# Moving the output products within a chunk of expert attention, and tying each spread of routing weights to its product

## The edit

The output products of chunk c-1 are spaced over chunk c from 2.6 us of planned time on, where they were spaced from 1.1 us on. Each `bc` gets a place of its own, 2.4 us of planned time ahead of its `og`. After the last chunk the products are spaced over 10 us by the same functions.

```diff
 PV_LAG = 2
-BC_AHEAD = 2
-OUT_FROM = 1.1
+OUT_FROM = 2.6
+BC_AHEAD = 2.4
...
 def outputs(c):
 
-    events = []
-    for g in range(E // 2 + BC_AHEAD):
-        events += [("bc", c, g)] if g < E // 2 else []
-        events += [("og", c, g - BC_AHEAD)] if g >= BC_AHEAD else []
+    events = [("og", c, g) for g in range(E // 2)]
     return events[:-2] + [("sum", c, 0)] + events[-2:]
+
+
+def with_spreads(placed):
+
+    return placed + [(at - BC_AHEAD, ("bc", *e[1:])) for at, e in placed if e[0] == "og"]
...
-        placed = spaced(main, 0.0, total) + spaced(out, OUT_FROM, total) + [(0.0, ("rw", c, 0))]
+        placed = spaced(main, 0.0, total) + with_spreads(spaced(out, OUT_FROM, total)) + [(0.0, ("rw", c, 0))]
...
-    order += outputs(CHUNKS - 1)
+    last = with_spreads(spaced(outputs(CHUNKS - 1), 0.0, 10.0))
+    order += [e for _, e in sorted(last, key=lambda p: p[0])]
```

## The computation

```python
rw = _gating(hidden_states, sim_matrix, gates)          # routing weights, (b, t, 16)
q = einsum('bte,bted->btd', rw, einsum('btc,ecd->bted', hidden_states, q_proj))
k = ...   # the same with k_proj
v = ...   # the same with v_proj
scores = einsum('bqd,bkd->bqk', q, k) * scale           # head size 64
scores = where(causal, scores, -inf)
attn = einsum('bqk,bkd->bqd', softmax(scores, axis=-1), v)
mixed = attn[:, :, None, :] * rw[..., None]
return einsum('bted,edc->btc', mixed, o_proj)
```

## Where the time went without the edit

| | us |
|---|---|
| median of 3 runs (1128.2 to 1137.13) | 1129.75 |
| the profiled execution: its own time | 1129.84 |
| its span in the profile | 1127.8 |
| TensorE matmuls, busy | 940.0 (83%) |
| VectorE, busy | 765.6 (68%) |
| ScalarE, busy | 491.5 (44%) |
| GpSimd, busy | 336.6 (30%) |

### Profiler output for the unedited kernel

How to read it: one execution, slowest core, us unless ns; L and a number is a source line. 1 busy time by engine, 2 the same in 40 slices (tenths; PEclk the granted TensorE clock), 3 DMA queues, 4 the chain that set the end, 5 groups by cost and what they waited for, 6 DMA issues and landing times.

```text
span 1127.8 us, 15323 instructions
## 1 busy us (share of the span) xinstructions
PE 940.0 (83%) x5062; PEld 742.8 (66%) x5062; DVE 765.6 (68%) x2145; ACT 491.5 (44%) x1060; POOL 336.6 (30%) x358
## 2 busy tenths in 40 slices
PE   1828763738799999899989987979999999999994
PEld 1526532525589999766566655769999856666664
DVE  4476749576778989766366715769898966456623
ACT  2436573426544555533434235535554543333330
POOL 1525550325656766400000002137676500000000
PEclk9968876868989999899999998989999989999998
DMA  6000000000000000042232220000000032223223
GB/s 209 1 0 1 1 1 0 1 0 1 0 1 1 1 1 1 3 143 70 72 96 85 71 72 1 1 1 2 1 1 2 1 119 82 67 85 97 71 72 94
DMA packets 27326, 43.06 MB, mean 38 GB/s; under 512 B 4976, under 2 KB 9072, under 8 KB 26992
## 3 DMA queue, kind: packets, MB, share of 16 engines
q1 hardware_dynamic: 27248, 42.09, 11.9%
HBM read 39.45 MB, written 2.62 MB: 37 GB/s over the span
## 4 chain that ended last, share of the span: by engine, by line
PE 70%; DVE 16%; issue 7%; ACT 5%; POOL 1%; DMA 0%; DVEq 0%; ACTq 0%
PE PS L729 22%; PE PS L847 11%; PE PS L820 10%; PE PS L784 3%; PE PS L808 2%; PE PS L809 2%; PE PS L624 2%; PE PS L711 2%; PE PS L654 2%; DVE X L1666 2%; PE PS L829 1%; PE PS L575 1%; DVE xn L1347 1%; PE PS L580 1%; PE PS L639 1%
## 5 line engine op out<-in xcount | busy, mean ns | idle before, releaser
L1121 ACT ACTIVATE prod<-PS,gate_s 128x192 f32<-128x192 f32 x384 | 140.5, 418 | 124.9 <-PE PS L729 120.4
L1590 DVE SCALAR_TENSOR_TENSOR acc<-PS,gate_s,acc 128x192 f32<-128x192 f32 x512 | 188.0, 406 | 7.1 <-PE PS L729 5.5
L729 PE MATMUL PS<-wqkv_h,xt_h 128*128 128x384 f32 x512 | 181.3, 354 | 2.1 <-ACT prod L1121 2.0
L729 PE MATMUL PS<-wqkv_l,xt_h 128*128 128x384 f32 x512 | 174.0, 340 | 0.0
L729 PE MATMUL PS<-wqkv_h,xt_l 128*128 128x384 f32 x512 | 174.0, 340 | 0.0
L1162 ACT ACTIVATE p_t<-PS 128x512 f32<-128x512 f32 (+3 forms) x160 | 83.7, 531 | 184.2 <-PE PS L811 110.7
L847 PEld LDWEIGHTS PS<-late,mx_s 128*128 128x128 f32 x1024 | 131.5, 195 | 49.0 <-issue 23.5
L847 PE MATMUL PS<-late,mx_s 128*128 128x128 f32 x1024 | 139.1, 282 | 20.9 <-DVE mx_s L1658 14.3
L820 PE MATMUL PS<-p_t,qkv 128*65 128x512 f32 (+3 forms) x320 | 143.6, 534 | 0.0
L1626 DVE TENSOR_REDUCE row_max<-PS 128x1 f32<-128x512 f32 (+3 forms) x160 | 93.4, 608 | 52.7 <-PE PS L784 36.1
L729 PEld LDWEIGHTS PS<-wqkv_h,xt_h 128*128 128x128 f32 x512 | 97.3, 190 | 11.8 <-DVE acc L1590 3.7
(11 more groups left out here) (241 smaller groups left out, 1689.7 us busy)
## 6 DMA issues: line engine op xcount, KB each, us to landing
mx_s<-spread SPq DMA_DIRECT2D x256, 128.0 KB, 2.9
out_dram<-X SPq DMA_DIRECT2D x1, 2048.0 KB, 8.7
raw<-wqkv_dram SPq DMA_DIRECT2D x1, 1536.0 KB, 6.3
late<-late_dram SPq DMA_DIRECT2D x1, 1024.5 KB, 8.5
early<-early_dram SPq DMA_DIRECT2D x1, 745.5 KB, 4.2
spread<-rw_t SPq DMA_DIRECT2D x16, 32.0 KB, 1.6
raw<-split_dram SPq DMA_DIRECT2D x1, 384.0 KB, 8.6
w_gx<-w_in_dram SPq DMA_DIRECT2D x8, 1.0 KB, 2.0
```

The costliest lines, as they stand in the source:

```text
L729: last = nc.tensor.matmul(bank(4 + g % RING)[:, 0:2 * QKV], x_part[:, par, tok], w_part[:, cols], start=(m == 0), stop=(m == 2))
L1121: nc.scalar.activation(prod[:, t % 2, 2 * m + h, :], bank(4 + g % RING)[:, h * QKV:(h + 1) * QKV], ACT.Copy, scale=gate_s[:, par, t, e:e + ...
L1590: last = v.scalar_tensor_tensor(acc[:, q, h, :], y, weight, acc[:, q, h, :], ALU.mult, ALU.add)
```

## Timing with the edit

The kernel now needs 0.86% less time.

The changed kernel takes 1121.18 us (1119.16 to 1122.32), the kernel before 1129.9 us beside it: a ratio of 0.9914, 95% interval 0.9893 to 0.9935, so 8.7 us less. In a second set of runs the ratio was 0.9935 (0.9918 to 0.9952). The profiled execution has a span of 1118.0 us where it was 1127.8 us.

What follows compares the result with a forecast made beforehand. The prediction took TensorE to bound both expert stages. Of 14.4 us of waits to hide, 2 us for the exponential and 1 us for new waits were taken off: 11.4 us gained, 1118.4 us, range 1113 to 1126.

Steps and rivals of the forecast that it cites:

- The bound: Both expert stages: TensorE limits them, hardly resting in the chunks except just after a chunk begins.
- The main cause: Chunk boundaries: the first output product waits for VectorE's addition (1.12 us), statistics (0.87 us), then multiplication; at most 1.4 us.
- The gain at hand: Chunk boundaries: hiding seven waits, 7.2 us in the second stage, gives at most 14.4 us over both stages.
- The exponential: A row's last chunk: the third score product waits for the first exponential, about 0.5 us at four boundaries, 2 us.
- Other waits that stayed or came: Later in a chunk: multiplications lead their products by 2.4 us, beside VectorE's maxima; 1 us allowed for new waits.
- The way to a slower kernel that the forecast named: Later in chunks: queued maxima make most of 112 output products wait about 0.2 us, 22 us, ending near 1140 us.
- The sum: Whole kernel: 14.4 - 2 - 1 = 11.4 us gained, giving 1118.4 us.
- What was given back: Attention chunks: 2 us of score products waiting for the exponential and 1 us of new waits later in chunks.

## Looking back

### Why the prediction was right, and which terms were off

**The bound was right.** The forecast took TensorE as the limit in the attention chunks, resting only at each chunk's first output product. With the score and value work put ahead of that product and nothing else changed, the kernel took 1122.42 us against 1127.89 us for the kernel before (0.9942). With the multiplications' places changed and the product left early, it took 1135.09 us. With TensorE's order left alone and 0.87 us of statistics taken out of VectorE's chain ahead of the multiplication, it took 1119.26 us (0.9909).

**The main cause.** TensorE stood idle 1.0 to 1.4 us at six chunk boundaries of each expert stage, because VectorE did an addition (1.12 us), its statistics (0.87 us) and only then the multiplication that the first output product needs. The change puts that product 1.5 us later in TensorE's list, behind work that doesn't need the chain. The waits for the multiplication fell from 14.4 to 1.8 us over both stages, and in the second stage the second to the last chunk take 186.36 us where they took 189.78 us.

**The gain at hand was nearly all at the boundaries.** The forecast took all seven waits of a stage, 14.4 us in the two, as boundary waits that the product's later place hides. One in each stage is a wait of 0.28 us behind the last chunk, which went as well; the other six, at the boundaries, hold 6.89 us a stage, 13.8 us in all.

**The exponential was a cost at eight boundaries, not four.** The forecast saw that a chunk's third score product would now reach TensorE before the chunk's first exponential had read the bank that the product writes, and charged 0.5 us at the last chunk of each row, 2 us in all. It measured 0.48 us there, as forecast, and 0.71 us at the third chunk of each row too: 4.8 us in eight waits. At those third chunks a 0.41 us wait of the first score product for `q_max` (which carries the row maxima) went away in exchange, because the small product that feeds it now comes ahead of the last output product. Net 4.8 - 4 x 0.41 = 3.2 us. The cause is ScalarE's queue: two copies of the attention result (1.20 us) and one of the sums (0.59 us) stand ahead of that exponential. With the copy of the sums behind it, all eight waits were gone, the chunks were 2.0 to 2.1 us shorter in each stage, and the kernel took 1119.38 us where the changed one beside it took 1121.68 us.

**Other waits that stayed or came were 2.2 us, not 1 us.** In the first chunk of the second row the first output product still waited 0.54 us for its multiplication, a later one 0.36 us among the maxima, and a score product for the maxima waited 0.54 us for its bank where it had waited 0.35 us. That is 1.1 us a stage. The way to a slower kernel that the forecast named, most of the 112 later products waiting for a multiplication queued behind maxima, did not come: one of 56 in a stage did, for 0.36 us.

**The waits also cost clock, which the forecast had no term for.** In the kernel before, and in the one with only the multiplications' places changed, TensorE's granted clock fell behind three of the 22 boundary waits of over 1 us, to 0.60, 0.57 and 0.57 of 2.4 GHz in the 4 us stretches read from there, and the stage became about 1.6 us longer each time (191.36 us with one such fall against 189.78 us with none; 194.56 us with two against 191.29 us with none). In the profiles of the kernels without these waits the clock between the marks was 1.00. Why it fell behind these three and not behind the others no run shows.

**The sum.** All waits of TensorE between the two marks of the second stage (the first score product of the second chunk, and the first output product behind the last) go from 9.29 to 5.05 us, 4.24 us less, or 8.5 us in two stages. The stretch itself is only 3.4 us shorter, 6.8 us in two. About 0.8 us a stage is lost outside the waits that rows name. Before and after, over that stretch:

```profile
916.00:1105.70 189.70, 177.08 (x992) 121.69 (x992) 104.61 (x221) 70.13 (x131) 0.00 (x0) 1.00 0.27 84
910.10:1096.40 186.30, 177.59 (x992) 122.02 (x992) 104.41 (x221) 69.47 (x131) 0.00 (x0) 1.00 0.28 87
```

For the same 992 matmuls TensorE is busy 177.59 us where it was 177.08 us, so by the profile 0.5 us of it is in the matmuls themselves; with the statistics moved and TensorE's order left alone it is 177.08 us again. What lengthens them in the new order no run isolates.

So 11.4 us were forecast and 8.7 us measured (7.2 us in the second set). The mechanism held. What was given back was put too low, 3 us where the rows show 5.4 us and 1.6 us outside the rows, and part of the gain lies outside the forecast's terms: of the 9.8 us between the two profiled launches 6.8 us stand in the chunks at full clock, 1.6 us in the clock that fell behind a wait, and 1.3 us outside the chunks. The ratio of 0.9914 fell just short of the 1% that the forecast gave the larger chance (0.5, against 0.44 for within 1%).

### What to carry to other kernels

When an engine waits at the same event in every round, look at what stands ahead of the producer in its own queue: 0.87 us of statistics that nothing needed yet held up TensorE for about as long, twelve times a launch, and with them moved back the chunks of a stage were 5.4 us shorter. Putting independent work ahead of the waiting event hides the chain, but it brings that work up against its own producer; before reordering, read when the next buffer it needs comes free, here a bank that an exponential had yet to read. A queue's early item can also be put too far ahead: the multiplication listed before the addition only moved the wait on to the addition.

### What was not expected of the hardware

The same 48 output products behind the last chunk of a stage, after the same wait of 3.2 us for the addition, took between 6.1 and 8.5 us, going with the clock that TensorE was granted in them. The two tails of the kernel before, by stretch (busy time of each engine with its instructions in brackets, granted clock, DMA share, GB/s):

```profile
675.50:684.60 9.10, 8.77 (x74) 8.48 (x74) 5.37 (x13) 0.00 (x0) 0.00 (x0) 1.00 0.01 2
1105.70:1116.50 10.80, 10.45 (x72) 9.96 (x72) 5.36 (x13) 0.00 (x0) 0.00 (x0) 0.84 0.01 2
```

Those of the changed kernel with the copy of the sums moved, in its first run:

```profile
668.40:678.40 10.00, 9.99 (x61) 9.87 (x62) 5.32 (x13) 0.00 (x0) 0.00 (x0) 0.70 0.01 2
1094.80:1106.40 11.60, 11.49 (x72) 11.20 (x72) 5.38 (x13) 0.00 (x0) 0.00 (x0) 0.73 0.01 1
```

Against 1.00 and 0.84, a clock of 0.70 and 0.73 means that TensorE spent more of these stretches at 1.2 GHz than at 2.4 GHz. Before each, over the chunks, it had run at a granted clock of 0.99 or 1.00 and then rested 3.22 us. The Trainium skill says in "TensorE: Matmul & The Clock Gate", Part 1, that the array's clock falls to half when the engine has little to do and is given back by activity; the rows agree that it falls after the rest in every tail but one, that of the kernel before in its first stage, where it stayed at 1.00. Why one tail falls further than another no run here shows. It is worth about 1 us a stage: all four tails of that kernel, and both of the one with the later statistics, were between 0.70 and 0.74 (8.3 to 8.5 us), while the changed kernel had 0.83 in both of its first profile (7.2 us) and 0.72 and 0.84 in its second. This may be part of why 4.1 us gained inside the chunks by moving the copy show as 2.3 us in the kernel's time; each profile is one launch, so it isn't shown.
